# Layer 0's left factor read from PSUM instead of SBUF, in a tower of three interaction layers

## What was changed

ScalarE copies `rep` (117 partitions x 512) into `left0`, a view of the PSUM bank `top[1]`, once for each chunk, and VectorE's products of layer 0 read `left0` in place of `rep`. The loads of `rep` have a semaphore of their own (`rep_in`) and are issued as soon as the copy of the chunk before is made (`left_ready`), ahead of the wait for the products of the chunk before; the loads of `rot` stay behind that wait. The copy of chunk p+3 waits for `rep_in` and for the products of chunk p+2, and stands in ScalarE's order after the last high part of layer 2 and before the copy of the stack tile.

```diff
--- before.py
+++ after.py
@@ -128,6 +128,8 @@
         xk = [bank(f"xk{n}") for n in range(2)]
         tp = bank("tp")
         top = [bank(f"top{n}") for n in range(2)]
+
+        left0 = top[1][0:ROWS0, :]
         h1_banks = (top[0], top[1], tp, z[0])
 
         ids_in = sem("ids_in")
@@ -147,6 +149,8 @@
         xt_ready = sem("xt_ready")
         stored = sem("stored")
         copied = sem("copied")
+        rep_in = sem("rep_in")
+        left_ready = sem("left_ready")
         rot_first = sem("rot_first")
         rot_rest = sem("rot_rest")
         bc_in = [[sem(f"bc_in{b}_{n}") for n in range(SECTIONS)] for b in range(2)]
@@ -229,11 +233,13 @@
             def load_rotations(c):
                 at = c * CHUNK_ROWS
                 if c:
+                    sp.wait_ge(left_ready, c)
+                for r in range(ROT_PER_TILE):
+                    src = bass.AP(fields.tensor, at, [[N, FIELDS], [1, N]])
+                    sp.dma_start(rep[r * FIELDS:(r + 1) * FIELDS, :], src).then_inc(rep_in, 16)
+                if c:
                     sp.wait_ge(whole_ready, wholes_to(0, c - 1, G0 - 1))
                     sp.wait_ge(raw_ready, splits_to(0, c - 1, G0 - 1))
-                for r in range(ROT_PER_TILE):
-                    src = bass.AP(fields.tensor, at, [[N, FIELDS], [1, N]])
-                    sp.dma_start(rep[r * FIELDS:(r + 1) * FIELDS, :], src).then_inc(rot_first, 16)
                 for first, last, arrived in ((0, GT, rot_first), (GT, T0, rot_rest)):
                     for r in range(ROT_PER_TILE):
                         tiles = len(range(r + first * ROT_PER_TILE, min(ROT, last * ROT_PER_TILE), ROT_PER_TILE))
@@ -380,6 +386,14 @@
                 act.activation(xt[:, 0, :], tp[:, 0:PART], ACT.Copy).then_inc(xt_ready, 1)
                 act.activation(xt[0:rest, 1, :], tp[0:rest, PART:2 * PART], ACT.Copy).then_inc(xt_ready, 1)
 
+            def left_factor(c):
+
+                act.wait_ge(rep_in, (c + 1) * 16 * ROT_PER_TILE)
+                if c:
+                    act.wait_ge(whole_ready, wholes_to(0, c - 1, G0 - 1))
+                    act.wait_ge(raw_ready, splits_to(0, c - 1, G0 - 1))
+                act.activation(left0, rep[:, :], ACT.Copy).then_inc(left_ready, 1)
+
             def high_part(layer, c, g):
                 k, m = SPLIT_NO[layer, c, g], ROWS[layer]
                 act.wait_ge(raw_ready, k + 1)
@@ -433,6 +447,7 @@
             act.wait_ge(dense_t, 1)
             act.activation(denseT[:, :], top[0][0:DENSE, :], ACT.Copy).then_inc(dense_ready, 1)
 
+            left_factor(0)
             for p in range(-2, CHUNKS + 1):
                 if p + 2 in IN:
                     for g in SPLIT[0]:
@@ -456,6 +471,9 @@
                 if p in IN:
                     for g in SPLIT[2][1:]:
                         high_part(2, p, g)
+                if p + 3 in IN:
+                    left_factor(p + 3)
+                if p in IN:
                     stack_part(2, p)
                 if p + 1 in IN:
                     layer1_kept(p + 1)
@@ -515,13 +533,14 @@
                     nc.vector.tensor_tensor(whole[0:rows, n % WHOLE_SLOTS, 0:len(tiles)], left, right, ALU.mult).then_inc(whole_ready, 1)
 
             def layer0(c):
-                dve.wait_ge(rot_first, (c + 1) * 32 * ROT_PER_TILE)
+                dve.wait_ge(left_ready, c + 1)
+                dve.wait_ge(rot_first, (c + 1) * 16 * ROT_PER_TILE)
                 for g in range(G0):
                     if g == 1:
                         dve.wait_ge(rot_rest, (c + 1) * 16 * ROT_PER_TILE)
                     tiles = tiles_of(0, g)
                     m = LAST0 if T0 - 1 in tiles else ROWS0
-                    product(0, c, g, rot[0:m, tiles[0]:tiles[-1] + 1, :], rep[0:m, None, :].to_broadcast([m, len(tiles), N]))
+                    product(0, c, g, rot[0:m, tiles[0]:tiles[-1] + 1, :], left0[0:m, None, :].to_broadcast([m, len(tiles), N]))
                     lows(LAG)
 
             def fields_layer(layer, c):
```

## What the kernel has to compute

```python
x0 = xk = e                                   # [512, 39, 16]
for idx, (W, b) in enumerate(params):         # W: [39, fk, 128], fk = 39, 64, 64
    z = einsum('bhd,bkd,hks->bsd', x0, xk, W) + b[None, :, None]
    z = relu(z)
    if idx != 2:
        xk = z[:, :64, :]; direct.append(z[:, 64:, :])
    else:
        direct.append(z)
z = sum(concatenate(direct, axis=1), axis=-1)     # [512, 256]
h = concatenate([z, dense_ctx], axis=1)           # [512, 272]
h = maximum(h @ W_top1 + b_top1, 0)
h = maximum(h @ W_top2 + b_top2, 0)
y = h @ W_top3                                    # [512, 1]
```

## Where the time went without the edit

| | |
|---|---|
| time, median of 3 runs | 708.59 us (704.96 to 708.79) |
| the profiled execution: its time, its span | 708.69 us, 706.9 us |
| PE busy | 635.9 us (90%) |
| DVE (VectorE) busy | 601.0 us (85%) |
| ACT (ScalarE) busy | 244.8 us (35%) |
| POOL (GpSimd) busy | 351.6 us (50%) |
| granted TensorE clock, mean | 0.969 |
| chain that ended last | PE 83%, DMA 7%, DVE 4%, SPq 3% |
| L515 DVE whole<-rot,rep x48 | 63.4 us busy, 1347 ns each; idle before 27.9 us, 27.8 of it for DMA rot<-fields |
| L507 DVE raw<-rot,rep x16 | 19.4 us busy, 1214 ns each; idle before 17.9 us, all for DMA rot<-fields |
| L491 DVE low<-raw,high x128 | 162.0 us busy, 1266 ns each |
| L327 POOL stack<-stack_raw,stack x32 | 44.6 us busy, 1393 ns each |
| L395 ACT stack<-stack_raw 128x512 x32 | 20.2 us busy, 632 ns each |

### Profiler output for the unedited kernel

One profiled execution on the slowest core, in us unless ns is written; L12 is line 12 of the kernel. 1 busy time (PEld: TensorE's weight loads), 2 busy tenths in 40 slices (PEclk: granted clock), 3 DMA queues, 4 the chain that ended last, 5 costly groups with the idle time before them and its releaser, 6 DMA issues.

```text
span 706.9 us, 5986 instructions
## 1 busy us (share of the span) xinstructions
PE 635.9 (90%) x1856; PEld 347.7 (49%) x1856; DVE 601.0 (85%) x548; ACT 244.8 (35%) x315; POOL 351.6 (50%) x391
## 2 busy tenths in 40 slices
PE   0142679999999999999999999999999999999998
PEld 0020335555555555555555555555555555555544
DVE  0220768999999999999999999999999999999920
ACT  0210242434434434343443334344344343432312
POOL 6765045374756657464746464747566222132210
PEclk9985698999999999999999999999999999999999
DMA  8587087959586776859494949494867668070100
GB/s 204 102 295 168 12 225 230 279 146 251 157 231 194 165 258 143 286 127 301 106 316 89 302 103 278 128 265 142 232 194 189 228 150 275 30 268 1 61 0 0
DMA packets 95118, 126.05 MB, mean 178 GB/s; under 512 B 30312, under 2 KB 38222, under 8 KB 95087
## 3 DMA queue, kind: packets, MB, share of 16 engines
q1 hardware_dynamic: 87935, 124.32, 60.7%
q0 software_dynamic: 5120, 1.32, 2.3%
q10 hardware_dynamic: 2032, 0.04, 0.2%
HBM read 123.09 MB, written 6.39 MB: 183 GB/s over the span
## 4 chain that ended last, share of the span: by engine, by line
PE 83%; DMA 7%; DVE 4%; SPq 3%; issue 1%; POOL 1%; ACT 1%; DVEq 0%; ACTq 0%
PE z L575 53%; PE z L565 9%; PE z L566 8%; PE z L567 8%; DMA rot<-fields 3%; DMA bc<-fields 2%; DVE low L491 1%; POOL emb L309 1%; DMA fields<-xt 1%; DVE whole L515 1%; DVE raw L507 1%; PE z L582 1%; PE z L583 1%; PE z L635 1%; SPq L241 1%
## 5 line engine op out<-in xcount | busy, mean ns | idle before, releaser
L575 PE MATMUL z<-whole,w 128*128 128x512 f32 (+2 forms) x928 | 433.4, 600 | 31.2 <-DVE whole L515 30.4
L575 PEld LDWEIGHTS z<-whole,w 128*128 128x128 f32 (+2 forms) x928 | 177.0, 192 | 188.0 <-issue 172.1
L388 ACT ACTIVATE high<-raw 128x1024 fp32r<-128x1024 f32 (+1 forms) x128 | 135.3, 1058 | 363.4 <-DVE raw L507 312.0
L515 DVE TENSOR_TENSOR whole<-bc,xk 128x1024 f32<-128x1024 f32 (+1 forms) x208 | 229.6, 1127 | 6.7 <-issue 2.4
L309 POOL DMA_INDIRECT emb<-in_tables,rows_all x160 | 194.9, 1218 | 54.1 <-issue 52.9
L491 DVE TENSOR_TENSOR low<-raw,high 128x1024 fp32r<-128x1024 f32 (+1 forms) x128 | 162.0, 1266 | 0.7 <-ACT high L388 0.7
L565 PE MATMUL z<-high,w_high 128*128 128x512 f32 (+1 forms) x256 | 141.8, 554 | 19.2 <-DVE low L491 19.1
L507 DVE TENSOR_TENSOR raw<-bc,xk 128x1024 f32<-128x1024 f32 x112 | 135.5, 1210 | 0.0
L327 POOL TENSOR_TENSOR stack<-stack_raw,stack 64x512 fp32r<-64x512 f32 x32 | 44.6, 1393 | 180.5 <-ACT stack L395 179.6
L566 PE MATMUL z<-high,w_low 128*128 128x512 f32 (+1 forms) x256 | 102.6, 401 | 0.0
L567 PE MATMUL z<-low,w_high 128*128 128x512 f32 (+1 forms) x256 | 102.4, 400 | 0.0
(11 more groups left out here) (52 smaller groups left out, 162.3 us busy)
## 6 DMA issues: line engine op xcount, KB each, us to landing
bc<-fields SPq DMA_DIRECT2D x64, 1024.0 KB, 8.5
rot<-fields SPq DMA_DIRECT2D x32, 390.0 KB
bc<-fields SPq DMA_DIRECT2D x16, 768.0 KB
rot<-fields SPq DMA_DIRECT2D x48, 156.0 KB
rot<-fields SPq DMA_DIRECT2D x16, 312.0 KB
bc<-fields SPq DMA_DIRECT2D x32, 128.0 KB
rep<-fields SPq DMA_DIRECT2D x48, 78.0 KB
fields<-fields SPq DMA_DIRECT2D x16, 234.0 KB
```

What stands on the lines that cost most here:

```text
L388: act.activation(high[0:m, k % PART_SLOTS], raw[0:m, k % RAW_SLOTS], ACT.Copy).then_inc(high_ready, 1)
L515: nc.vector.tensor_tensor(whole[0:rows, n % WHOLE_SLOTS, 0:len(tiles)], left, right, ALU.mult).then_inc(whole_ready, 1)
L575: ins = nc.tensor.matmul(z[layer][:, :], w[layer][0:m, WHOLE_AT[layer, t], :], whole[0:m, k % WHOLE_SLOTS, u], start=(t == 0), stop=(layer ...
```

## Measured

Run time stayed within half a per cent, down by 0.46%.

The changed kernel takes 704.78 us (median of 22 runs, 700.26 to 708.87) against 708.63 us for the kernel before (median of 22 runs, 704.96 to 709.94). The ratio is 0.9954 with a 95% interval of 0.9935 to 0.9974: faster, by 0.46%. The profiled execution took 706.99 us, its span is 704.9 us.

A forecast was written before the change was run, and what follows sets the result against it. VectorE was taken to lead full phases, with TensorE close behind. Saving 0.5 us over about 11 phases (5.5 us) plus 0.1 to 0.2 us over the last two, about 6 us in all, gave 702.3 us, range 698 to 706.5.

The forecast's parts named there:

- Layer 0's first product would fall from 2.29 to 1.21 us: Layer 0's first product, left factor in PSUM: 1.21 us expected, saving 1.08 us of VectorE's time in each full phase.
- The new copy on ScalarE would not matter: ScalarE, busy 14.81 of 37.47 us, adds one copy of 512 columns, 0.63 us, off the path.
- The way to a slower kernel that had been feared: GpSimd's stack subtraction starts 0.63 us later, hits a low half, and the start is held back: 711 us; slower 0.05.
- hold the start back: Part of the feared slower case: the left copy, standing after the late rows, delays the start; then 711 us.
- The earlier load would bring nothing: First three chunks: VectorE waits for rotations (27.8 and 17.9 us), still on the same queue; no gain there.
- TensorE would let 0.5 us of the 1.08 us through in each phase: Full phases with gathers: TensorE's estimated pace of 36.9 to 37.0 us leaves 0.5 us less than 37.47.
- a late phase of 37.09 us: Late phase without GpSimd's gathers, slow product still there; TensorE waited for low halves five times, 1.9 us in all.
- The sum of 6 us: Whole kernel: full phases with gathers and the last two together save about 6 us.
- a gain above 0.5%: Whole kernel: faster by over 0.5% given 0.72, within 0.5% 0.23, slower 0.05.
- 5.5 us and 0.1 to 0.4 us: About 11 full phases with gathers save 5.5 us; the second term, for the last two, was given as 0.1 to 0.2 us.

## Afterwards

### Why the prediction was right, and which term of it was off

The main cause: the change takes 1.08 us of VectorE's time out of each phase, and TensorE, whose own pace is 37.24 us a phase, lets only 0.12 us of it through. Phases of 37.48 us became phases of 37.36 us. VectorE gives 0.96 us back in two new waits for TensorE. The pace was measured by taking 2.2 us a phase of VectorE's work out of both kernels: both then run phases of 37.24 us, and VectorE waits 2.8 and 3.0 us for TensorE. With TensorE's work cut by six matmuls a phase, the same change is worth 7.5 us (697.21 to 689.70 us); with all of TensorE's work it measured 3.9 us (708.63 to 704.78 us, ratio 0.9954, interval 0.9935 to 0.9974). The full phases are the part whose cause is shown. In the two traces they give 1.8 us; another 1.5 us comes in the start, whose cause is open.

- **Layer 0's first product would fall from 2.29 to 1.21 us, since its left factor would no longer be read from SBUF beside GpSimd's subtraction.** Right: 1.21 us, with the subtraction still beside it. With the copy sent to SBUF instead of PSUM and all else as in the change, a product of 2.29 us was back and the kernel took 707.43 us, ratio 0.9981 (0.9959 to 1.0003). The Trainium skill, page "SBUF — State Buffer", section "Who interferes with whom", says that a VectorE instruction with two SBUF inputs contends with a GpSimd instruction that reads SBUF, and that one with at most one SBUF input, outside the 2-port perf modes, does not. The trace agrees: 2.29 us with two, 1.21 us with one.
- **The new copy on ScalarE would not matter.** Right in the full phases: ScalarE is busy for 15.33 of 37.36 us. It does move the stack tile's subtraction later. With the copy in SBUF this moved the collision from the first product to the second; with PSUM there is nothing to collide with. The way to a slower kernel that had been feared, a subtraction 0.63 us later that meets a low half, didn't come: the subtraction starts 0.17 us behind the first product, where it started 0.24 us ahead of it, and still ends (290.28 us) before the next low half (292.83 us). Nor did the copy hold the start back: chunk 1's first product of layer 0 starts at 64.95 us (65.14 us before).
- **The earlier load would bring nothing.** As far as the runs show, right: with the load put back behind its wait the phases are the same 37.36 us, and the time of 706.56 us, ratio 0.9965 (0.9941 to 0.9989), can't be told from the changed kernel's.
- **TensorE would let 0.5 us of the 1.08 us through in each phase.** This is the term that was mis-sized: it measured 0.12 us. The prediction put TensorE's own pace at 36.9 to 37.0 us; it is 37.24 us, as both kernels show once VectorE has 2.2 us less to do. The estimate came from a late phase of 37.09 us, and that was the time between two starts of VectorE's layer 0, not a phase of TensorE. VectorE could start its next layer sooner because the low half that meets GpSimd's sums took 1.21 instead of 1.59 us there. The starts of TensorE's first layer 0 weights, in the timeline of the kernel before, give that phase as 595.39 - 558.03 = 37.36 us:

```profile
558.03 0.42 PEld L575 LDWEIGHTS z<-whole,w 117*128 117x128 f32 x2
...
595.39 0.42 PEld L575 LDWEIGHTS z<-whole,w 117*128 117x128 f32 x2
```

  TensorE's pace alone would have let 0.24 us through (37.48 to 37.24). The other half is lost to a low half that TensorE still waits for. Before the change TensorE loses about 0.12 us of a phase at each of two low halves. One is layer 0's, which comes late behind the long product. TensorE's weight loads there, before and after the change:

```profile
296.20 0.19 PEld L575 LDWEIGHTS z<-whole,w 117*128 117x128 f32 x1 [0.24 <-issue]
297.08 0.19 PEld L565 LDWEIGHTS z<-high,w_high 117*128 117x128 f32 x1 [0.69 <-DVE low L491]
297.18 0.19 PEld L566 LDWEIGHTS z<-high,w_low 117*128 117x128 f32 x1
```

```profile
294.31 0.19 PEld L594 LDWEIGHTS z<-whole,w 117*128 117x128 f32 x1 [0.24 <-issue]
294.74 0.19 PEld L584 LDWEIGHTS z<-high,w_high 117*128 117x128 f32 x1 [0.24 <-issue]
295.17 0.19 PEld L585 LDWEIGHTS z<-high,w_low 117*128 117x128 f32 x1 [0.24 <-issue]
```

  From the first to the third it was 0.98 us and is 0.86 us: that is the phase's gain. The other is layer 2's first low half, which is longer beside GpSimd's sums (1.59 us before the change, 1.60 us after it, against 1.21 us). There the same distance is 0.97 us before and 0.99 us after the change:

```profile
280.08 0.19 PEld L594 LDWEIGHTS z<-whole,w 128*128 128x128 f32 x1 [0.24 <-issue]
280.97 0.19 PEld L584 LDWEIGHTS z<-high,w_high 128*128 128x128 f32 x1 [0.69 <-DVE low L509]
281.07 0.19 PEld L585 LDWEIGHTS z<-high,w_low 128*128 128x128 f32 x1
```

  With 2.2 us less work for VectorE this distance too is 0.86 us, and the phase 37.24 us. This is read from the traces; no run takes that collision away alone.

- **The sum of 6 us.** Measured were 3.9 us in the medians, within 0.5% where a gain above 0.5% had been held the likeliest. The terms (5.5 us and 0.1 to 0.4 us) make a little less than the 6.3 us from 708.59 us to the forecast of 702.3 us. In the two traces it is 1.8 us over eleven phases (from the transposes of chunk 4 to those of chunk 15: 412.9 us before, 411.1 us after; 1.3 us of it are 0.12 us a phase, the rest comes mainly from phases of up to 37.71 us in the kernel before, in which a further low half was long, 1.31 to 1.43 us), 1.5 us in the start, where the prediction had expected nothing (chunk 4's transposes begin at 150.7 and at 149.2 us), and 1.3 us lost in the end (from chunk 15's transposes 143.3 us and 144.6 us). Together that is the 2.0 us by which the spans differ, 706.9 to 704.9 us.
- **The end.** Its loss goes with the clock. The windows of 680 to 690 us, before and after, have a granted clock of 0.83 and 0.66:

```profile
680.00:690.00 10.00, 10.00 (x23) 4.49 (x22) 0.00 (x0) 0.69 (x1) 1.74 (x4) 0.83 0.00 0
```

```profile
680.00:690.00 10.00, 10.00 (x17) 3.96 (x16) 0.00 (x0) 0.00 (x0) 1.21 (x4) 0.66 0.00 0
```

  TensorE gets 23 matmuls done in the one and 17 in the other. The weight loads that read the sums of `direct` begin 3.2 us earlier after the change (682.60 against 685.80 us) and the last four of them only 1.95 us earlier (692.80 against 694.75 us). From 686 to 688 us they stand 0.80 us apart in both traces (the granted clock of 686 to 690 us is 0.61 and 0.70), and from 690 us on 0.40 us (granted clock 1.00). Among the 22 runs of the changed kernel the three with the highest mean granted clock (0.980) took 700.3 to 701.3 us, and the four with the lowest (0.964) 707.7 to 708.9 us. That the single profiled executions differ by 2.0 us and the medians by 3.9 us fits a stretch that the clock disturbs more in one execution than in another; no run here isolates it.
- **The start.** Chunk 4's transposes begin at 150.7 us before and at 149.2 us after; at 151.6 us with the copy in SBUF, at 149.7 us with the late load, and at 150.8 and 148.3 us in the two kernels with less work for VectorE, without and with the change. All with the left factor in PSUM are ahead of all without it, by 1.1 to 3.3 us, one execution each. VectorE waits for loads in this stretch, the granted clock is 0.79 and 0.89 from 30 to 60 us and 0.69 and 0.70 from 60 to 95 us, before and after, and the product that waits for chunk 1's later rotations starts at 72.85 us before and 71.90 us after. Why the left factor in PSUM would help there is open. In the two kernels with less work for TensorE the order is the other way, 145.2 us without and 147.9 us with the change, so that the start's gain isn't shown to be the change's.

### What to carry to other kernels

When two engines are both near full, the worth of a saving on the leading one is at most its distance to the other's own pace (0.24 us here), and less where the other still waits somewhere (0.12 us here). That pace has to be read from the other engine's instructions: the time between two like instructions of it, in a stretch where it doesn't wait. A period read from the leading engine's starts can be shorter than a phase, as its lead grows or shrinks. To measure the pace, cut a microsecond or two of work on the leading engine and see where the period stops. A VectorE product whose length doubles beside a GpSimd instruction is a sign that both read SBUF; one operand from PSUM ended it here.

### What the runs showed of the hardware that was not expected

Which of the two pays in a collision changes with a few tenths of a microsecond. The same pair, GpSimd's subtraction for the stack tile and VectorE's products of layer 0, cost VectorE 1.08 us in the kernel before (the subtraction began 0.24 us ahead), and in the kernel with its copy in SBUF (it began 0.03 us behind) cost GpSimd 1.05 us first and VectorE's next product 1.07 us after it. The same page and section of the Trainium skill say that the issue order decides who blocks; these two cases agree. The low half of layer 2 shows the limit of reading it from a trace: with a recorded lead of the sum of 0.21 us both times, once VectorE paid 0.38 us and once GpSimd 1.3 us (0.72 and 2.03 us for the sum).

GpSimd's gathers gained too. Their mean fell from 1218 to 1020 ns when VectorE stopped reading two SBUF operands in layer 0, and with the copy sent to SBUF it was 1208 ns; the second gather of a phase, 1.95 us long beside two such products before, takes 0.95 us. In the full phases GpSimd is busy for 19 to 23 of 37 us and doesn't set their length.
